# Four row scatters in unit 0 of attention B, and the first expert tiles between the last heads of each attention

**Trace summary.** One profiled execution on the slowest core, in us unless ns is written; L12 is line 12 of the kernel. 1 busy time (PEld: TensorE's weight loads), 2 busy tenths in 40 slices (PEclk: granted clock), 3 DMA queues, 4 the chain that ended last, 5 costly groups with the idle time before them and its releaser, 6 DMA issues.

```text
span 2169.4 us, 39456 instructions
## 1 busy us (share of the span) xinstructions
PE 2033.1 (94%) x11622; PEld 1630.8 (75%) x11622; DVE 1551.0 (71%) x4607; ACT 1436.3 (66%) x3761; POOL 1138.2 (52%) x1342
## 2 busy tenths in 40 slices
PE   7899999999999999899999999898998989889995
PEld 5677777777777777688877788686777777668884
DVE  7877777777777777578777776666675756647877
ACT  5777777777777786645546776676676757555445
POOL 4665555555555555535335746565655655434432
PEclk9999999999999999999999999999999999999998
DMA  4344412021202010534442432222221212243548
GB/s 135 137 143 145 144 32 93 32 92 32 92 32 93 32 52 11 207 93 136 124 150 76 147 100 87 66 77 83 76 91 53 87 37 71 96 146 111 155 130 278
DMA packets 76647, 215.55 MB, mean 99 GB/s; under 512 B 12692, under 2 KB 47796, under 8 KB 73496
## 3 DMA queue, kind: packets, MB, share of 16 engines
q1 hardware_dynamic: 63480, 176.58, 25.1%
q0 software_dynamic: 12960, 36.46, 4.8%
HBM read 155.51 MB, written 128.81 MB: 131 GB/s over the span
## 4 chain that ended last, share of the span: by engine, by line
PE 74%; DVE 12%; ACT 7%; issue 3%; POOL 2%; DMA 2%; SPq 0%; ACTq 0%; DVEq 0%; POOLq 0%
PE bank L630 6%; PE bank L650 5%; PE bank L2291 5%; PE bank L612 5%; PE bank L1539 4%; PE bank L597 3%; PE bank L2265 3%; PE bank L2267 3%; PE bank L2266 3%; PE bank L598 3%; PE bank L1524 3%; PE bank L1440 2%; PE bank L1441 2%; PE bank L1442 2%; PE bank L543 2%
## 5 line engine op out<-in xcount | busy, mean ns | idle before, releaser
L1158 POOL TENSOR_TENSOR P<-P,rc 128x128 f32<-128x128 f32 (+3 forms) x512 | 359.1, 731 | 345.8 <-DVE rc L956 345.7
L948 DVE CUSTOM_DVE_ANT_0 P<-bank,tab 128x512 f32<-128x512 f32 (+3 forms) x512 | 241.1, 485 | 107.3 <-PE bank L598 103.6
L773 ACT ACTIVATE P<-P,mn 128x128 f32<-128x128 f32 (+3 forms) x512 | 281.7, 552 | 33.0 <-DVE mn L948 29.2
L2582 POOL DMA_INDIRECT yD<-Yf,place x142 | 140.4, 989 | 257.0 <-ACT Yf L2367 244.7
L784 ACT COPY PT<-bank 128x512 f32<-128x512 f32 (+1 forms) x384 | 194.0, 516 | 101.4 <-PE bank L612 94.2
L2043 POOL TENSOR_TENSOR q<-rf,q 128x512 fp32r<-128x512 f32 x128 | 162.9, 1295 | 168.9 <-ACT q L1658 168.7
L2032 POOL TENSOR_TENSOR rf<-rp 128x512 f32<-128x512 f32 x128 | 165.8, 1296 | 145.8 <-DVE rp L1862 145.0
L612 PE MATMUL bank<-cst,P 128*128 128x128 f32 x1280 | 207.3, 277 | 15.6 <-POOL P L1158 9.9
L597 PE MATMUL bank<-q 128*128 128x512 f32 (+3 forms) x512 | 184.8, 372 | 15.9 <-DVE mn L948 11.5
L612 PEld LDWEIGHTS bank<-cst,P 128*128 128x128 f32 x1280 | 152.5, 141 | 43.4 <-POOL P L1158 14.4
L924 DVE TENSOR_TENSOR q<-bank,q 64x512 fp32r<-64x512 f32 x256 | 175.7, 687 | 7.2 <-ACT q L764 1.3
(11 more groups left out here) (266 smaller groups left out, 5906.4 us busy)
## 6 DMA issues: line engine op xcount, KB each, us to landing
hS<-in_c_fill SPq DMA_DIRECT2D x128, 544.0 KB, 4.0
Gf<-hS SPq DMA_DIRECT2D x142, 136.0 KB
yg<-yD SPq DMA_DIRECT2D x14, 512.0 KB, 5.0
X<-in_x SPq DMA_DIRECT2D x8, 512.0 KB, 5.2
stage<-in_w SPq DMA_DIRECT2D x8, 512.0 KB, 3.7
w1hD<-W1A SPq DMA_DIRECT2D x8, 512.0 KB
w1lD<-stage SPq DMA_DIRECT2D x8, 512.0 KB
rD<-xn SPq DMA_DIRECT2D x8, 512.0 KB, 3.0
```

Of the source, the lines that this page charges most:

```text
L773: i = e.activation(ps, ps, ACT.Exp, bias=mn[:, pb, t:t + 1], scale=-1.0, accum_out=rs[:, pb, t:t + 1])
L948: e.tensor_tensor_reduce(out=P[:, pb, OFF[t]:OFF[t] + w], in0=score(h, t), in1=tab[:, 512 - w:512], scale=-SLOPES[h % 16], scalar=3e38, op ...
L1158: i = e.tensor_tensor(ps, ps, rc[:, h % 3, t:t + 1].broadcast_to([128, w]), ALU.mult)
```

**Old kernel.**

- Median of 3 runs: 2169.72 us
- Profiled execution, own time: 2171.33 us
- Its span, first to last instruction: 2169.4 us
- TensorE clock granted, mean: 0.975
- TensorE matmul busy: 2033.1 us (94%)
- TensorE weight load busy: 1630.8 us (75%)
- VectorE busy: 1551.0 us (71%)
- ScalarE busy: 1436.3 us (66%)
- GpSimd busy: 1138.2 us (52%)
- Chain that ended last: TensorE 74%, VectorE 12%, ScalarE 7%, DMA 2%

**Reference program.**

```python
x = x + attn_a(layernorm(x))   # 16 heads of 64, causal, a slope per head
x = x + ffn(layernorm(x))      # rms norm, 8 experts, top 2, swiglu
x = x + attn_b(layernorm(x))   # 8 heads of 128, causal, rotary
x = x + ffn(layernorm(x))      # the same experts once more

# ffn, for every row:
vals, idx = top_k(flat @ gate_w.T + gate_b, 2); wts = softmax(vals)
act = swiglu(flat @ mlp1_w[e] + mlp1_b[e])
y   = act @ mlp2_w[e] + mlp2_b[e]            # only the two chosen e are needed
out = x + sum(wts * y[chosen])
```

**Change tried.** Three things.

1. In B, GpSimd issues the four scatters that were left (n = 4 to 7) all in unit 0, behind its rotary sums, instead of two in unit 0 and two in unit 1.
2. In both attentions a part of the expert stage moves ahead. In A, the turns of tiles 0 and 1 and the reads of three expert numbers come in front of head 126's turns, and up products 0 and 1 between the turns of heads 126 and 127. In B, the turns, the reads and up product 0 come in front of the last unit's turns, and up product 1 follows `attend`. Tile 1 is turned into bank 3, which is free earlier than bank 5. `x_high` of tiles 0 and 1 moves from ScalarE to VectorE, and `gate(0)` goes in front of ScalarE's last copies. VectorE takes `low_heads` of the last two units behind these tiles.
3. In experts 0 the weights come piece by piece during the last sentence of A, as in experts 1 already; the loads of tiles 0 to 3 stand behind most of them.

```diff
@@ attention A, tensor
                             else:
+                                if hl == 0:
+                                    ahead[0](e)
                                 for part in range(3):
                                     turn_p(h, part)
+                                if hl == 0:
+                                    ahead[1](e)
@@ attention A, scalar
                             copy_p(h, 2)
+                            if u == NU - 1 and hl == 0:
+                                gate_ahead(e, 0)
@@ attention A, sync
-                    for bt in range(NB):
+                    for bt in range(NB - 1):
...
-                    for a in range(4):
-                        load(e, 0, q, a)
                     e.wait_ge(d_w1o, 32 * E + 48)
-                    e.wait_ge(q.m_qk, 2 * NU)
-                    e.wait_ge(q.m_v, 64)
@@ attention B, scalar
                         copy_p(u, 2)
+                        if u == NU - 1:
+                            gate_ahead(e, 0)
@@ attention B, vector
-                        else:
-                            low_heads(u - 1)
                         between(u, 4)
@@ attention B, gpsimd
-                        elif bt > 1 and p < 2:
-                            for n in (2 * p + 4, 2 * p + 5):
+                        elif bt > 1 and p == 0:
+                            for n in range(4, 8):
                                 put_rows(e, q, 1, bt - 2, n, hh)
@@ experts
                 def x_bank(a):
-                    return bank[(2, 5)[a % 2]]
+                    return bank[3 if a == 1 else (2, 5)[a % 2]]
...
+                def turn_ahead(e):
+                    flip_x(e, 0)
+                    flip_x(e, 1)
+                    for a in range(3):
+                        chosen_expert[a] = expert(e, a)
+
+                def up_ahead(e):
+                    up(e, 0)
+                    if not last:
+                        up(e, 1)
@@ experts, tensor
-                    flip_x(0)
-                    flip_x(1)
-                    for a in range(3):
-                        chosen_expert[a] = expert(a)
-                    up(0)
-                    flip_x(2)
-                    up(1)
-                    flip_x(3)
+                    if last:
+                        up(e, 1)
+                    flip_x(e, 2)
+                    flip_x(e, 3)
                     outproj(BL, 0)
@@ experts, scalar
-                    x_high(0)
-                    x_high(1)
+                    gate(e, 1)
                     x_high(2)
-                    gate(0)
                     x_high(3)
-                    gate(1)
-                    gate(2)
+                    gate(e, 2)
@@ experts, vector
+                    def x_high(a):
+                        src = x_bank(a)[:, 0:256].rearrange("p (a b) -> p a b", a=2)
+                        e.wait_ge(f_x, T0 + a + 1)
+                        e.tensor_copy(XTh[:, a], src).then_inc(a_fx, 1)
...
-                    x_low(0)
-                    x_low(1)
+                    for a in range(2):
+                        x_high(a)
+                        x_low(a)
+                    if last:
+                        low_heads(NU - 2)
+                    act(0)
                     if last:
                         low_heads(NU - 1)
+                    act(1)
                     x_low(2)
-                    act(0)
+                    x_low(3)
                     act_end(0)
-                    act(1)
-                    x_low(3)
                     act_end(1)
@@ experts, sync
-                    if not last:
-                        e.dma_start(flat(W1l[:]), w1lD).then_inc(d_w, 16)
-                        e.dma_start(flat(W1h[:, W1_STAY:E]), w1hD[:, W1_STAY:E]).then_inc(d_w, 16)
-                        e.dma_start(W2[:], T["w2"]).then_inc(d_w2, 16)
...
+                    e.wait_ge(q.m_v, 8 * NB)
+                    e.dma_start(flat(W1l[:, 2:6:3]), w1lD[:, 2:6:3]).then_inc(d_w, 16)
+                    for x in (0, 6):
+                        e.dma_start(W2[:, x:x + 2], T["w2"][:, x:x + 2]).then_inc(d_w2, 16)
+                    columns_free(0, NU - 4)
+                    if not last:
+                        e.dma_start(flat(W1h[:, 4:8:2]), w1hD[:, 4:8:2]).then_inc(d_w, 16)
+                    store_r(BL - 1)
+                    columns_free(1, NU)
+                    for a in range(4):
+                        load(e, ph, q, a)
+                    if not last:
+                        e.dma_start(flat(W1h[:, 5:8:2]), w1hD[:, 5:8:2]).then_inc(d_w, 16)
```

More of the change, by code:

```diff
@@ L513, in halves, with tensor @@
                     return 4 * u + 2 * j + 2
-                def tensor(e):
+                def tensor(e, ahead):
                     def turn4(src, kc, out, o=bank[7]):
@@ L736, in tensor, with scalar @@
                     return outproj, gate_turn, gate_logits, logits_back
[L739 removed]
+                def scalar(e, gate_ahead):
                     def split(n):
@@ L2227, in scores_over, with expert, flip_x @@
                     e.wait_ge(q.m_x, 2 * NB)
+                def expert(e, a):
+                    if a == 0:
+                        e.wait_ge(r_et, 2 * ph + 1)
+                    if a == L1:
+                        e.wait_ge(r_et, 2 * ph + 2)
+                    return e.value_load(etab[0:1, a:a + 1], min_val=0, max_val=E - 1)
+                def flip_x(e, a):
+                    o = x_bank(a)
+                    e.wait_ge(d_g[a % 4], 16 * (ph * ((NS + 3 - a % 4) // 4) + a // 4 + 1))
+                    if a < 2:
+                        e.wait_ge(q.v_mx, (8, 4)[ph] * NU)
+                    else:
+                        e.wait_ge(v_fx, T0 + a - 1)
+                    if a == 3:
+                        e.wait_ge(q.a_pt, (6, 3)[ph] * NU)
+                    for kc in range(2):
+                        i = e.transpose(o[:, kc * 128:(kc + 1) * 128], G[:, a % 4, kc * 128:(kc + 1) * 128], ident)
+                    i.then_inc(f_x, 1)
@@ new lines, in up @@
+                def up(e, a):
+                    k, o = a % 2, up_bank(a)
+                    if a == 0:
+                        e.wait_ge(p_w1, 2 * E)
+                        e.wait_ge(d_w, (144, 320)[ph])
+                    e.wait_ge(v_fx, T0 + a + 1)
+                    if a > 2:
+                        e.wait_ge(v_gl, 3 * (T0 + a - 3) + 2)
+                    ex = bass.ds(chosen_expert[a], 1)
+                    for kc in range(2):
+                        wh = W1h[:, ex, kc].rearrange("p x n -> p (x n)")
+                        wl = W1l[:, ex, kc].rearrange("p x n -> p (x n)")
+                        e.matmul(o[:], XTh[:, k, kc], wh, start=kc == 0, stop=False)
+                        e.matmul(o[:], XTh[:, k, kc], wl, start=False, stop=False)
+                        i = e.matmul(o[:], XTl[:, k, kc], wh, start=False, stop=kc == 1)
+                    i.then_inc(f_up, 1)
@@ new lines, in turn_ahead, with gate @@
+                def turn_ahead(e):
[7 more added lines that the diff above has]
+                        up(e, 1)
+                def gate(e, a):
+                    e.wait_ge(v_gl, 3 * (T0 + a) + 1)
+                    if a > 2:
+                        e.wait_ge(v_ac, T0 + a - 2)
+                    e.activation(sg[:, a % 3], gl[:, a % 3], ACT.Sigmoid, scale=ALPHA).then_inc(a_sg, 1)
@@ L2347, in x_high @@
                         e.copy(XTh[:, k], src).then_inc(a_fx, 1)
-                    def gate(a):
-                        e.wait_ge(v_gl, 3 * (T0 + a) + 1)
-                        if a > 2:
-                            e.wait_ge(v_ac, T0 + a - 2)
-                        e.activation(sg[:, a % 3], gl[:, a % 3], ACT.Sigmoid, scale=ALPHA).then_inc(a_sg, 1)
                     def turned(a):
@@ L2404, in scalar @@
                         if a + 3 < NS:
-                            gate(a + 3)
+                            gate(e, a + 3)
                         if a == 10:
@@ L2605, in flat, with columns_free @@
                         return w.bitcast(F32).rearrange("p x k n -> p x (k n)")
-                    if not last:
-                        e.dma_start(flat(W1l[:]), w1lD).then_inc(d_w, 16)
-                        e.dma_start(flat(W1h[:, W1_STAY:E]), w1hD[:, W1_STAY:E]).then_inc(d_w, 16)
-                        e.dma_start(W2[:], T["w2"]).then_inc(d_w2, 16)
-                    else:
-                        def columns_free(half, units):
-                            cs = slice(512 * half, 512 * half + 512)
-                            e.wait_ge(q.m_qk, 2 * units)
-                            for x in (0, 3, 6):
-                                e.dma_start(W1l[:, x:x + 2, half].bitcast(F32), w1lD[:, x:x + 2, cs]).then_inc(d_w, 16)
-                            for x in (2 + half, 4 + half):
-                                e.dma_start(W2[:, x], T["w2"][:, x]).then_inc(d_w2, 16)
+                    def columns_free(half, units):
```

(20 more changed lines are left out.)

62 lines of the change are left out of this document (12 added, 50 removed).

**Forecast.** TensorE, 94% busy, was taken as the bound, with waits and slow clock left to remove. 53.4 + 1.7 + 4.0 - 3.0 = 56.1 us; 2171.3 - 56.1 - 1.6 (to the median) = 2113.6 us, range 2106 to 2128.

**Effect.** Change in run time: -2.8%.

| | Before | After |
|---|---|---|
| Device time, median | 2170.5 us | 2110.4 us (2109.4 to 2112.3) |
| Profiled execution: span | 2169.4 us | 2110.3 us |
| Clock of TensorE, mean | 0.975 | 0.988 |

The two were timed beside each other: ratio 0.9721, 95% interval 0.9704 to 0.9738, some 60 us less. Forecast were 2113.6 us, with a range of 2106 to 2128 and a chance of 0.97 for faster. The profiled execution took 2112.3 us, 1.9 more than the median, so its account can be set against the forecast's terms.

What follows compares the result with a forecast made beforehand.

Steps and rivals of the forecast that it cites:

- Part 1: Attention B, sentences 2 to 7: four scatters in unit 0 end the stall between units 1 and 2, gaining 53.4 us.
- rival (a): B, unit 2: another wait comes up and only the waiting goes, 45.1 us gained, 2124.6 us; chance 0.12.
- The cover of 2.0 us: GpSimd, B's unit 0: 2.0 us idle remain before the low parts; beyond it they would delay unit 2's scores.
- The clock: B, between attend of units 4 and 5: two more clock falls than now, 3.0 us lost (1.2 gained to 7.5 lost).
- half of the six: B's sentences 2 to 7: the clock falls between units 4 and 5 in half of them, 1.5 us each.
- Part 2: End of attention A: the new order removes waits of 1.15 and 1.03 us, less 0.5 for reads, gaining 1.7 us.
- my upper bound of 1.03: End of A: three expert-number reads on TensorE's queue cost at most 1.03 us, the old wait they fitted into.
- Part 3: End of attention B: the new order shortens TensorE's idle time and keeps its clock up, gaining 4.0 us (1.0 if it falls).
- the comparison that I leaned on: End of B: idle time shrinks from 2.43 to some 1.4 us, near A's 1.15 without a fall, so the clock holds.
- Rival (e): B's unit 0: each scatter holds GpSimd until landed, up to 4.9 us, so the kernel is slower, 2182 us; chance 0.02.
- Rival (c): B's unit 0: VectorE keeps GpSimd from sending the two added scatters, 2117.5 us; chance 0.05.

Runs made afterwards that it cites:

- pad_5: The changed kernel with five idle GpSimd products behind the four scatters of unit 0 in B's sentences 2 to 7: 2108.3 us in one execution.
- pad_12: The changed kernel with twelve idle GpSimd products behind the four scatters of unit 0 in B's sentences 2 to 7: 2139.0 us in one execution.
- scatters_only: The kernel before with only the scatter edit, all four old scatters of attention B in unit 0: 2115.0 us, ratio 0.9748.
- a_end_off: The changed kernel with attention A's end put back into the old order: 2114.6 us, ratio 0.9737.
- ends_only: The changed kernel with B's scatters put back into units 0 and 1: 2164.1 us, ratio 0.9972.
- three_one: The changed kernel with three old scatters in unit 0 and the last one in unit 1 of B's sentences 2 to 7: 2158.8 us in one execution.
- reads_12: The changed kernel with the three expert numbers read four times over on TensorE's queue, 12 reads, at both attentions' ends: 2124.6 us in one execution.
- b_no_up: The changed kernel with both up products and tile 0's sigmoid behind B's last unit, only the two tile turns ahead: 2114.4 us in one execution.
- list_both: The changed kernel with VectorE's listing pieces moved to other slots in both attentions, to keep clear of GpSimd's two-tile products: 2112.3 us, ratio 0.9739.
- no_hold: The changed kernel with VectorE's small operation dd (L388, held in A's sentence 7) computed by another instruction: 2111.7 us, ratio 0.9733.
- b_end_off: The changed kernel with attention B's end put back into the old order: 2113.5 us, ratio 0.9742.

**Why the prediction was right, and where its steps were off.**

**Part 1: 53.4 forecast, 52.6 measured** (103.43 - 50.82). Reading the price of a stalled unit off sentence 1, where the same unit runs without old scatters, gave 8.33 us; five sentences measured 8.31 to 8.34. The slow clock and the smaller waits went with the stall, so rival (a) is out. The missing 0.8 us are sentence 7's, at 9.21: its table work was in the trace of before, under the stall, and I priced it at the rate of a sentence that has none. I should have asked of each of the six what its engines still have to do in that unit. Between units 2 and 3 another 0.8 was lost (9.00 before, 9.78 after).

**The cover of 2.0 us** was right as GpSimd's idle time (2.07), but it isn't a hard edge: pad_5 went 0.25 beyond it for nothing, and by pad_12 time is lost from about 3.0 us on. My reason was wrong too: not the scores of unit 2 but VectorE's wait for rstd, with the reciprocal queued behind it, comes first.

**The clock, -3.0 forecast, +1.3 in the profiled execution** (between attend of units 4 and 5 of sentence 5, 18.13 to 16.84 us; no fall came new): the worst-sized term. I took the fall between units 4 and 5 for half of the six sentences, on two falls in seven. Over all profiles, sentences 1 to 6, it fell in 5 of 60 such places of the ten kernels without the stall (1 in the changed kernel, 2 in scatters_only, 2 in a_end_off), and in 5 of 24 in before, ends_only, three_one and pad_12, which have one. So removing the stall did not bring more falls; it may bring fewer, but these counts are too small to show that. The same falls carried over unchanged to the new kernel would have given 0 for this term and 2110.6 for the sum. The step that failed is "half of the six": nothing in the trace stood for more falls than before.

**Part 2: 1.7 forecast, 2.3 measured.** The reads were put at 0.5 of 1.0 and cost nothing, as they lie under attend. Their own length, 1.9 to 2.2 us by the estimate from reads_12, is four times what I allowed, and above my upper bound of 1.03: that bound was no bound, since part of the time was hidden in the old place too.

**Part 3: 4.0 forecast, 4.9 measured**, of it 2.3 for the order and 2.6 for the clock. That the clock held was taken for the right reason in part: less idle time ahead of the last unit. b_no_up shows that 2.00 us can still drop it. And the comparison that I leaned on, some 1.4 us near the 1.15 that A's end went through, doesn't carry: in a_end_off the clock fell after 1.16 us at that place. The up product had to wait for its weights, which I had cost at nothing; it hid in the wait for the tile's split: in a_end_off, where the split is the last to come, the up product starts 1.97 us after the tile turns do, in the changed kernel 2.14 after. That is luck, as list_both shows.

**Not foreseen**: 2.9 us lost in A, 2.4 of them the hold, which hangs on some 0.03 us between two engines and comes in kernels with and without part 1. The 1.7 us gained in experts 0 and B's first sentences need not belong to the change: from A's output product to attend 0 of B's sentence 2 the kernel before took 436.5 us and the changed one 434.8, but scatters_only, which runs the same code as before up to there, took 433.3.

Forecast span gain 56.1, measured 59.1: +3.0, of it -0.8 part 1, +4.3 clock, +0.6 part 2, +0.9 part 3, -0.8 units 2 to 3 of sentence 7, -2.9 A and +1.7 the stretch behind it. Rival (e) needed 4.15 us a scatter, and they went out at 1.27. Rival (c), scatters held by VectorE, did not come either: all four went out in a row.

**What to carry to other kernels.**

When a buffer is written again, the wait is set by its last reader: find the last transfer of the old contents, and move every one that stands as late. Half a move (three_one) brought a tenth of the gain. The price after the move is best read where the same unit already runs without the stall, corrected for what else the stall had covered in each instance. And don't book a random event, such as a fall of the clock, against a change unless the trace shows why the change should bring more of it.

**What the runs showed of the hardware.**

- A small VectorE operation on SBUF tiles stood until GpSimd's products beside it ended: 3.44 us for 0.17 (A, four products back to back), 2.87 for 0.2 (no_hold), 1.08 and 1.37 (B). The Trainium skill, page "SBUF — State Buffer", section "SBUF: two separate sides", has it that the two engines share a port under an exclusive lock, that it concerns VectorE in a two-port mode or with two SBUF inputs against a GpSimd operation that reads SBUF, and that whoever starts first has it for the whole instruction. In B the ends of the rows agree with that (1823.38 against 1823.36); the starts do in the first of the two rows, while in the second VectorE's row starts 0.04 us ahead of GpSimd's and in no_hold 0.08 ahead, and both were held all the same. In A the measured hold is longer than one instruction: it ran over four products (2.75 us) and began 0.67 us ahead of the first of them, during a scatter, where the operation started 0.32 us behind the scatter's start, but not where it started 0.27 to 0.29 behind. No run here shows why, nor in which mode these operations ran.
- A read of a number from SBUF on TensorE's queue took 0.63 to 0.74 us, an estimate from the gaps of 5.71 and 5.96 us that twelve leave (reads_12). Three hide behind 2.9 us of matmuls; twelve don't.
- With the same 2.42 us of idle time at the same place the clock fell in one profile (b_end_off) and not in another (scatters_only), and it fell with 2.00 (b_no_up). At the end of A, in the old order, it fell after 1.16 us (a_end_off) and held after 1.15 (before, scatters_only). With 1.36 to 1.96 us followed by an up product it held in all eight profiles; with 2.48 us there (list_both) it fell.
